# Fourth edge stage: queries gathered row by row, and query times key weight on VectorE

## The diff under test

Queries are no longer formed by a one-hot product. The query table is gathered by destination with four more indirect DMAs for each group on GpSimd, into a ring of four groups; padded edges' destinations (-1) are raised to 0 first. The product of queries and key weights goes from GpSimd to VectorE, just ahead of the product with the keys. The transposed one-hots on ScalarE, the copies of the queries and the loads of node windows and of local destinations are gone, and the key and value weights are loaded one step earlier in the order of the DMA queue.

```diff
-        QW = dram("QW", [NW, F])
+        QW = dram("QW", [N, F])
...
+                c.link(dve.tensor_scalar(dst_i[:], dst_i[:], 0, None, ALU.max))
...
-        WR = 2
+        QR = 4
+        e3_gq = [sem(f"e3_gq{k}") for k in range(UG)]
...
-        oneT = acc[:, 2, 0:2 * GT * W].rearrange("p (a e) -> p a e", a=2)
-        qs = acc[:, 2, 2 * GT * W:4 * GT * W].rearrange("p (a e) -> p a e", a=2)
-        win = acc[:, 2, 4 * GT * W:4 * GT * W + WR * GT * F].rearrange("p (t f) -> p t f", f=F)
+        qg = acc[:, 2, 0:QR * GT * F].rearrange("p (t f) -> p t f", f=F)
...
             def _(pool):
-                def weighted_query(g):
-                    slot = g % 2
-                    pool.wait_ge(e3_q, g + 1)
-                    pool.wait_ge(e3_n[slot], (g // 2 + 1) * 16)
-                    q = qs[:, slot, :].rearrange("p (t f) -> p t f", t=GT)
-                    pool.tensor_tensor(q, q, wkv[:, slot, :, 0:F], ALU.mult).then_inc(e3_wq, 1)
...
-                    if g > GR:
-                        weighted_query(g - GR - 1)
-                for g in range(groups - GR - 1, groups):
-                    weighted_query(g)
+                    if g >= QR:
+                        pool.wait_ge(e3_ev, (g - QR + 1) * 2)
+                    for t in range(GT):
+                        pool.indirect_dma_start(qg[:, (g % QR) * GT + t, :], None, QW, bass.IndirectOffsetOnAxis(
+                            ap=dst_i[:, g * GT + t:g * GT + t + 1], axis=0)).then_inc(e3_gq[g % UG], 16)
...
             def _(sp):
                 def weights_load(i, k):
                     g = i * UG + k
-                    wait(sp, e3_wq, g - 1)
-                    sp.sem_inc(e3_sp, 1)
...
-                        sp.dma_start(dl[:, k % 2, :], DL[:, cols].partition_broadcast(128)).then_inc(e3_dl[k % 2], 16)
...
-                        window_loads(win, sp, i, k, QW, F, e3_w, e3_Q, e3_sp, ring=WR)
-                    if lag(i, k, 2):
-                        weights_load(*lag(i, k, 2))
+                    if lag(i, k, 1):
+                        weights_load(*lag(i, k, 1))
...
             def _(act):
-                def queries(i, k):
...
-                    act.activation(qs[:, k % 2, :], bank[1][:], ACT.Copy).then_inc(e3_q, 1)
-
-                def places(i, k):
...
-                    act.activation(o, dl[:, k % 2, :], ACT.Abs, bias=iota_p[:, 0:1], scale=-1.0).then_inc(e3_ta, 1)
-                    act.wait_ge(e3_ta, g + 1)
-                    act.activation(o, o, ACT.Relu, bias=ones_c[:, 0:1], scale=-1.0).then_inc(e3_oT, 1)
...
             def _(pe):
-                def queries(i, k):
...
-                    for t in range(GT):
-                        last = pe.matmul(bank[1][:, t * 128:(t + 1) * 128], oneT[:, k % 2, t * 128:(t + 1) * 128],
-                                         win[:, (k % WR) * GT + t, :], start=True, stop=True)
...
                 def keys_and_values(i, k):
+                    dve.wait_ge(e3_gq[k], i * 64 + 64)
+                    dve.wait_ge(e3_n[k % 2], i * (UG // 2 * 16) + (k // 2 + 1) * 16)
+                    q = qg[:, k % QR * GT:(k % QR + 1) * GT, :]
+                    dve.tensor_tensor(q, q, wkv[:, k % 2, :, 0:F], ALU.mult).then_inc(e3_wq, 1)
                     dve.wait_ge(e3_V, g + 1)
                     dve.wait_ge(e3_wq, g + 1)
...
-                    dve.tensor_tensor(three(kt), kv_of(k)[:, :, 0:F], three(qs[:, k % 2, :]), ALU.mult).then_inc(e3_ev, 1)
-                    dve.wait_ge(e3_n[k % 2], i * (UG // 2 * 16) + (k // 2 + 1) * 16)
+                    dve.tensor_tensor(three(kt), kv_of(k)[:, :, 0:F], q, ALU.mult).then_inc(e3_ev, 1)
```

More of the change, by code:

```diff
@@ L1699, in _ @@
                     L(m[D:128, 0:NZ - 1, :], A["L3_gnn_" + w][:, 1:NS:2, :])
-                sp.dma_start(QW[N:NW, :], zero[:, 0:F]).then_inc(n3_o, 16)
                 sp.wait_ge(n3_dve, 8)
@@ L1704, in _ @@
                 sp.wait_ge(n3_qc, len(rounds(NJ, 4)))
-                sp.dma_start(QW[0:N, :].rearrange("(j p) f -> p j f", p=PN), tab[:]).then_inc(n3_o, 16)
-                sp.wait_ge(n3_o, 4 * 16)
+                sp.dma_start(QW.rearrange("(j p) f -> p j f", p=PN), tab[:]).then_inc(n3_o, 16)
+                sp.wait_ge(n3_o, 3 * 16)
                 sp.wait_ge(n3_l, NL3 * 16)
@@ L1758, in build @@
         e3_g = [sem(f"e3_g{k}") for k in range(UG)]
-        WR = 2
-        e3_w = [sem(f"e3_w{k}") for k in range(WR)]
+        QR = 4
+        e3_gq = [sem(f"e3_gq{k}") for k in range(UG)]
         e3_e = [sem(f"e3_e{k}") for k in range(2)]
         e3_n = [sem(f"e3_n{k}") for k in range(2)]
[L1763 to L1766, removed]
+        (e3_one, e3_oa, e3_X, e3_z, e3_wq, e3_V, e3_ev, e3_s, e3_S, e3_acc, e3_M, e3_Mx, e3_i, e3_pad, e3_sp) = [
+            sem("e3_" + x) for x in
+            ("one", "oa", "X", "z", "wq", "V", "ev", "s", "S", "acc", "M", "Mx", "i", "pad", "sp")]
         S3 = softmax_sems("b3", bank[7])
@@ L1773, in build @@
         one = tmp("one3", [128, OR * GT, 128])
-        dl = tmp("dl3", [128, 2, GT * W], BF16)
         wkv = tmp("wkv", [128, 2, GT, 2 * F])
@@ L1844, in body @@
                         cols = bass.ds(g * GT * W, GT * W)
-                        wait(sp, e3_oT, g - 1)
-                        sp.sem_inc(e3_sp, 1)
-                        sp.dma_start(dl[:, k % 2, :], DL[:, cols].partition_broadcast(128)).then_inc(e3_dl[k % 2], 16)
                         wait(sp, e3_z, g - 1)
@@ L1859, in _ @@
             def _(act):
-                def queries(i, k):
-                    g = i * UG + k
-                    act.wait_ge(e3_Q, g + 1)
-                    wait(act, e3_ev, (g - 1) * 2)
-                    act.activation(qs[:, k % 2, :], bank[1][:], ACT.Copy).then_inc(e3_q, 1)
-                def places(i, k):
[L1867 to L1870, removed]
-                    act.activation(o, dl[:, k % 2, :], ACT.Abs, bias=iota_p[:, 0:1], scale=-1.0).then_inc(e3_ta, 1)
-                    act.wait_ge(e3_ta, g + 1)
-                    act.activation(o, o, ACT.Relu, bias=ones_c[:, 0:1], scale=-1.0).then_inc(e3_oT, 1)
                 def one_hots(i, k):
@@ L1900, in body @@
                     p1, p2 = soft_1(i, k), soft_2(i, k)
-                    if lag(i, k, 1):
-                        queries(*lag(i, k, 1))
                     if p1:
                         softmax_act_1(act, S3, p1[0] * 2 + p1[1], 8)
-                    if lag(i, k, 0):
-                        places(i, k)
                     if p2:
@@ L1942, in transposes @@
                     last.then_inc(e3_X, 1)
-                def queries(i, k):
[L1945 to L1948, removed]
-                    for t in range(GT):
-                        last = pe.matmul(bank[1][:, t * 128:(t + 1) * 128], oneT[:, k % 2, t * 128:(t + 1) * 128],
-                                         win[:, (k % WR) * GT + t, :], start=True, stop=True)
-                    last.then_inc(e3_Q, 1)
                 def products(i, k, t):
@@ L1972, in body @@
                         transposes(i, k)
-                    if kv:
-                        queries(*kv)
                     if p1:
```

## The program it belongs to

```python
q   = (h @ Wq).reshape(n, H, DQK)             # one query row of 128 per node
wk  = mlp2(edge_features, k_w1, k_b1, k_w2, k_b2)   # 128 key weights per edge
wv  = mlp2(edge_features, v_w1, v_b1, v_w2, v_b2)
k   = tensor_product(h[src], edge_sh, wk, Cqk)      # ... ends with "* wk"
v   = tensor_product(h[src], edge_sh, wv, Cv)
attn = einsum('ehd,ehd->eh', q[dst], k)
alpha = segment_softmax(attn, dst)
upd  = segment_sum(v * alpha, dst) @ W_out
out  = batch_norm(h @ W_self + upd)
```

## The kernel as it stood

| | |
|---|---|
| time, median of 3 runs | 3880.11 us (3877.46 to 3880.86) |
| profiled execution: own time, span | 3886.83 us, 3885.1 us |
| busy over the span: TensorE, VectorE, ScalarE, GpSimd | 69%, 59%, 27%, 46% |
| 2850 to 3150 us, inside the stage: TensorE, VectorE busy of 300 us | 288.55, 225.01 us |
| the same stretch: granted TensorE clock, DMA engines' share | 0.98, 0.83 |

### Its profile

How to read it: one execution, slowest core, us unless ns; L and a number is a source line. 1 busy time by engine, 2 the same in 40 slices (tenths; PEclk the granted TensorE clock), 3 DMA queues, 4 the chain that set the end, 5 groups by cost and what they waited for, 6 DMA issues and landing times. The chain is left out here.

```text
span 3885.1 us, 58176 instructions
## 1 busy us (share of the span) xinstructions
PE 2671.6 (69%) x14132; PEld 2263.0 (58%) x14132; DVE 2291.5 (59%) x5044; ACT 1063.1 (27%) x2723; POOL 1792.4 (46%) x1813
## 2 busy tenths in 40 slices
PE   2477777750444444425777777399999999999995
PEld 2477667640333333313555556388888888888882
DVE  3344444531777787773444444257777777777775
ACT  1000000001554455410111110133444434434441
POOL 2666566305565666226666662343434434434410
PEclk7655655655666666557888887699999999999995
DMA  2233233224544455102444442598888888888850
GB/s 60 55 69 68 65 67 66 60 49 119 120 122 115 123 129 125 43 19 87 130 136 130 130 130 94 133 212 189 190 193 189 192 193 196 194 191 191 190 123 9
DMA packets 433884, 475.50 MB, mean 122 GB/s; under 512 B 200837, under 2 KB 304648, under 8 KB 433712
## 3 DMA queue, kind: packets, MB, share of 16 engines
q1 hardware_dynamic: 358832, 295.60, 33.3%
q0 software_dynamic: 59904, 123.64, 13.0%
q10 hardware_dynamic: 14976, 54.53, 3.8%
HBM read 408.18 MB, written 65.34 MB: 122 GB/s over the span
## 5 line engine op out<-in xcount | busy, mean ns | idle before, releaser
L1960 PE MATMUL psum<-ckv,z 128*128 128x256 f32 x4160 | 985.2, 388 | 5.1 <-issue 5.0
L1960 PEld LDWEIGHTS psum<-ckv,z 128*128 128x128 f32 x4160 | 777.4, 194 | 108.7 <-issue 6.4
L985 POOL DMA_INDIRECT ga<-T,src_i x416 | 431.1, 1036 | 363.1 <-PE psum L1098 146.3
L1823 POOL DMA_INDIRECT ga<-XX,src_i x416 | 397.2, 955 | 366.5 <-PE psum L1941 223.0
L275 POOL DMA_INDIRECT ga<-TA,src_i x416 | 416.2, 1001 | 251.9 <-DVE pre L481 139.6
L275 POOL DMA_INDIRECT ga<-T,src_i x416 | 398.4, 958 | 248.9 <-issue 111.9
L455 PE MATMUL psum<-wre,re 128*128 128x68 f32 x832 | 244.7, 393 | 211.4 <-DMA win<-TB 159.5
L2009 DVE TENSOR_TENSOR z<-psum,shb 128x2560 f32<-128x2560 f32 x104 | 293.8, 2825 | 159.2 <-PE psum L1941 88.5
L455 PEld LDWEIGHTS psum<-wre,re 128*128 128x128 f32 x832 | 202.0, 298 | 238.4 <-issue 161.3
L1816 POOL TENSOR_TENSOR acc<-acc,wkv 128x512 f32<-128x512 f32 x104 | 117.8, 1133 | 449.6 <-DMA wkv<-WKV 433.2
L1616 DVE TENSOR_TENSOR wkvo<-psum,b2kv 128x1024 f32<-128x1024 f32 x104 | 127.4, 1225 | 253.3 <-DMA ga<-T,src_i 140.1
(11 more groups left out here) (349 smaller groups left out, 4997.6 us busy)
## 6 DMA issues: line engine op xcount, KB each, us to landing
shb<-in_ea SPq DMA_DIRECT2D x104, 640.0 KB
WKV<-wkvo ACTq DMA_DIRECT2D x104, 512.0 KB
shb<-in_ea SPq DMA_DIRECT2D x104, 512.0 KB
wkv<-WKV SPq DMA_DIRECT2D x104, 512.0 KB
dl<-DL SPq DMA_DIRECT2D x312, 128.0 KB
acc<-QW SPq DMA_DIRECT2D x416, 64.0 KB
win<-TB SPq DMA_DIRECT2D x416, 32.0 KB
ga<-T,src_i POOLq DMA_INDIRECT x832
```

The costliest lines, as they stand in the source:

```text
L985: pool.indirect_dma_start(ga[:, ring(g) + t, :], None, T1, bass.IndirectOffsetOnAxis(ap=src_i[:, g * GT + t:g * GT + t + 1], axis=0)).then ...
L1823: pool.indirect_dma_start(ga[:, (g % GR) * GT + t, :], None, XX, bass.IndirectOffsetOnAxis(ap=src_i[:, g * GT + t:g * GT + t + 1], axis=0) ...
L1960: last = pe.matmul(kv_of(k)[:, t, :], z[:, k % 2, j, t * 128:(t + 1) * 128], ckv[:, j, :], start=(j == 0), stop=(j == NZ - 1))
```

## On the chip

The kernel now needs 12.6% more time.

| | before | after |
|---|---|---|
| time, median of 10 runs each, side by side | 3881.18 us (3870.73 to 3898.77) | 4373.86 us (4359.02 to 4385.21) |
| ratio, 95% interval | | 1.1257 (1.1234 to 1.128) |
| span of the profiled execution | 3885.1 us | 4361.6 us |
| mean spacing of VectorE's harmonics products, groups 16 to 96 | 12.34 us | 17.17 us |

The change costs 493 us, 12.6%. The spacing accounts for it: 104 groups times 4.83 us are 502 us. The first three layers take about what they took: the stage's first row gather starts at 2471.05 us, at 2479.13 before.

What follows compares the result with a forecast made beforehand. TensorE was taken to set the pace in most fourth-edge-stage steps, VectorE close behind. Saved matmuls less the added VectorE multiply, limited by slack, gave about 0.4 us per four steps, times 26, some 10 us: 3870 us, range 3832 to 3910.

Steps and rivals of the forecast that it cites:

- The step that failed: GpSimd in the fourth edge stage: eight gathers a step instead of four and a multiply, taken to fit, at no cost.
- The rival that the prediction named: VectorE's chain, 0.71 us longer, sets three steps in four: 16 us lost, 3896 us; slower by over 0.2%: chance 0.34.
- softmax step: Two of four edge-stage steps: first loses 0.15 us from slack 0.56; in the second all 0.71 would be lost before relief.
- plain step: Two of four edge-stage steps: slack 1.63 us, gain 0.92; the one right behind the softmax steps gets no gain.
- 1.06 us of matmuls saved: TensorE, each edge-stage step: eight query matmuls go, 1.06 us on the path.
- The single prices: Edge-stage estimates: VectorE query multiply 708 ns, scaling relief about 0.4 us, plain-step gain 0.92 us.
- this relief: VectorE's two-column scalings no longer run beside GpSimd's multiply: about 0.4 us returned where it falls.
- the forecast's sum: Four edge-stage steps: 0.9 - 0.15 - 0.3, about 0.4 us gained, times 26, some 10 us.

## Afterwards

### Why the prediction was wrong

The prediction was 3870 us, a gain of 10; measured were 4373.86 us, 12.6% slower. **The main cause is that GpSimd's gathers, eight in a row in each step instead of four, hold back many of TensorE's completion signals; those due 5 to 6 us into the run come out about 2 us after its last gather has been issued.** VectorE's product of the edges' harmonics with the gathered rows waits for two of these signals, of TensorE's transposes and of its last products. It started 4.95 us on average after the transposes had ended, where it had been 0.95. Since the gathers are in turn released by VectorE, the two form a ring, in the step read closely: about 10 us of gathers, 2 us until the signals come, 4.8 us of VectorE. The step went from 12.34 to 17.17 us.

- **The step that failed** was "GpSimd now issues eight gathers a step instead of four and a multiply; I take that to fit". As a count of GpSimd's time it was right: eight times 0.94 us with gaps of 0.30 are 10 us, less than the 12.34 us of a step. What was not asked is what a run of gathers does to others while it lasts. Four gathers more on the unchanged kernel, into a tile that nobody reads, took it from 3866.99 to 4198.18 us. The changed kernel with the gathers of queries replaced by plain loads of as many bytes took 3902.27 us. And the changed kernel with one wait more, which parts the eight gathers into four and four, fell to 4031.69 us.
- **It could have been read before the change.** In the unchanged kernel's trace, of 57 TensorE signals due 3 to 4 us after the first of four gathers, 53 came more than 0.1 us late; the median was 2.22 us. Hardly anyone waited for them then: the row that shows it, VectorE's additions under the name of an old load, came to 2.0 us in 1120.
- **The rival that the prediction named was of another kind.** The prediction's slow way, VectorE's chain in every softmax step and the plain step behind it, was priced at 16 us, 3896 us in all. Without query gathers the change cost 35 us: 3902.27 against 3866.99 us, 1.0094 times the kernel before. That the two totals lie close is luck: the kernel before ran 13 us faster beside the experiments, and the loss lies elsewhere, at the loop's turn (below). VectorE's longer chain is seen all the same: TensorE's weight loads waited 162.5 us for VectorE's additions where they had waited 51.2, 111 us more over some 87 steps, 1.27 us a step, against 1.06 us of matmuls saved.
- **The single prices held.** The query multiply on VectorE took 688 ns where 708 was expected. The small two-column scalings on VectorE, slowed by GpSimd's multiply, went from a mean of 236 ns to 160: four a step, 0.30 us, where about 0.4 was estimated. On this relief the Trainium skill (SBUF — State Buffer, Who interferes with whom) says that VectorE and GpSimd share a pair of ports as an exclusive lock; the trace agrees, 0.64 us for a scaling beside the multiply and 160 ns without it. With plain loads for the queries, the two plain steps of eight that follow neither the loop's turn nor a softmax gained 0.92 and 1.02 us, where 0.92 was forecast; the other four steps in mid-loop lost 0.09 to 0.44 us each, where nothing to 0.3 was forecast. These six steps gained 0.9 us together, about what the forecast's sum gives eight.
- **A term that was left out** is the turn of the hardware loop, every eighth step. With plain loads for the queries, the product after the turn came 20.28 us after the one before it instead of 17.33, and the next 13.34 instead of 11.70: 4.6 us lost in eight steps, more than the plain steps gain. Whether the plain loads have a part in this was not tried.
- **Late loads are not the cause**, though the profile names a DMA for the wait. The load named was last issued in an earlier layer, at 1565 us, on a semaphore that TensorE raises in this stage. In the step read closely the harmonics had been issued 30 us ahead and had landed 21 us ahead. With harmonics loaded for the first two groups only, the wait was still named so, and the kernel still took 4181.78 us. Traffic beside the gathers does lengthen the hold: taking those loads away gave back 192 us.

What stays open is what inside the chip holds TensorE, and how much of it is GpSimd's issuing and how much the gathers' packets. The ends of matmuls in the profile are modelled, so the trace does not prove that signals come late and not the matmuls; both look the same to VectorE. One thing speaks for the signals: in the step read closely, those of the products and of the transposes behind them were raised 0.06 us apart, at 3312.96 and 3313.02 us, while their matmuls end 0.44 us apart. In 26 of the 45 steps in which the products' signal was over 1 us late, the two came out 0.06 or 0.12 us apart.

### What to carry to other kernels

Before putting more indirect gathers on GpSimd, look at what the present ones do while they last: set the times at which TensorE's semaphores are raised beside the ends of its matmuls, run by run. An engine's free time is not free if its work delays another's signals; count the length of each unbroken run, keep runs shorter than the time until someone needs TensorE, and part a long one by a wait rather than release it all at once. When a named releaser was issued far ahead, or belongs to another layer, look at the semaphores themselves.

### What the runs showed of the hardware that was not expected

- TensorE's signals are late during a run of gathers: by 6.12 us in the median when due 5 to 6 us into a run of eight; VectorE's and ScalarE's are not (157 of 157 and 34 of 34 at once). With 1152 of some 2176 KB a step not loaded the kernel gained 192 us, so the DMA traffic has a part in it.
- A gather's row in the profile ends before its data has moved. The last gather of the step shown ends at 3311.01 us; the last of the gathers' packets, by the trace's packet records, ends at 3312.54. The Trainium skill (Perfetto Trace Analysis, DMA Instruction — SWDGE (GPSIMD)) says that the profile's end of such an instruction is the end of writing descriptors; the trace agrees.
